# Forming the plain matrix' high and low parts by rows in the first pair, and loading both for the square

**Profiler page.** The page is one execution under the profiler, slowest core; times in us unless marked ns, Lnnn a source line. Parts: engine busy times, 40 slices in busy tenths (PEclk is TensorE's granted clock), DMA queues, the critical chain, the costliest instruction groups (busy, mean ns, idle before and its releaser), DMA issues.

```text
span 866.8 us, 14954 instructions
## 1 busy us (share of the span) xinstructions
PE 848.0 (98%) x6119; PEld 796.0 (92%) x6119; DVE 560.0 (65%) x1374; ACT 287.4 (33%) x588; POOL 180.0 (21%) x238
## 2 busy tenths in 40 slices
PE   8999999999999989999999999999999999999996
PEld 7999999989888889999999999999988889888885
DVE  4567589999899985777686769551433343335555
ACT  5142625364161342425443544352123223210000
POOL 4134325241242430231022102210110000002222
PEclk9999999999999989999999999999999999999999
DMA  7532323164667497100210000000950000490123
GB/s 268 133 135 111 134 98 123 50 218 172 241 225 278 170 298 200 50 26 2 73 48 28 2 1 2 1 2 1 261 130 0 1 1 1 116 251 23 29 70 97
DMA packets 80595, 88.09 MB, mean 102 GB/s; under 512 B 3760, under 2 KB 68336, under 8 KB 79504
## 3 DMA queue, kind: packets, MB, share of 16 engines
q1 hardware_dynamic: 70144, 53.32, 21.1%
q0 software_dynamic: 9664, 33.69, 11.0%
q10 hardware_dynamic: 720, 0.13, 0.1%
HBM read 54.53 MB, written 32.60 MB: 101 GB/s over the span
## 4 chain that ended last, share of the span: by engine, by line
PE 77%; DVE 15%; ACT 4%; DMA 2%; issue 1%; POOL 1%; POOLq 0%; SPq 0%; DVEq 0%; ACTq 0%
PE ring L748 16%; PE ring L646 11%; PE ring L772 10%; PE ring L809 9%; PE att L697 9%; PE ring L717 3%; DVE r_plain L1330 3%; DVE r_plain L1333 3%; PE ring L711 3%; DVE unwanted_plain L1311 2%; PE ring L607 2%; PE ring L673 2%; PE ring L784 2%; PE ring L655 2%; PE ring L795 2%
## 5 line engine op out<-in xcount | busy, mean ns | idle before, releaser
L748 PE MATMUL ring<-r,at_hi 128*128 128x256 f32 x1024 | 194.0, 290 | 3.1 <-DMA at_hi<-plain_kept 3.1
L748 PEld LDWEIGHTS ring<-r,at_hi 128*128 128x128 f32 x1024 | 160.7, 194 | 3.3 <-DMA at_hi<-plain_kept 3.3
L748 PE MATMUL ring<-r,at_lo 128*128 128x256 f32 x512 | 145.9, 285 | 0.0
L697 PE MATMUL att<-h_ext_plain,r_plain 128*128 128x129 f32 x1024 | 122.2, 276 | 1.9 <-ACT r_plain L1035 1.6
L697 PEld LDWEIGHTS att<-h_ext_plain,r_plain 128*128 128x128 f32 x1024 | 118.2, 192 | 3.5 <-ACT r_plain L1035 3.0
L1035 ACT ACTIVATE r_plain<-r_plain,e_d 128x1024 f32<-128x1024 f32 x64 | 73.4, 1150 | 102.6 <-DVE r_plain L1333 102.6
L748 PEld LDWEIGHTS ring<-r,at_lo 128*128 128x128 f32 x512 | 98.9, 193 | 0.0
L646 PE MATMUL ring<-r,at_hi 128*128 128x256 f32 x512 | 94.3, 286 | 1.3 <-DVE xq L1292 1.1
L1613 POOL TENSOR_TENSOR neg_m<-mv,minus_t 128x8 f32<-128x8 f32 x24 | 13.0, 540 | 360.3 <-DVE mv L1360 173.1
L1311 DVE CUSTOM_DVE_ANT_0 unwanted_plain<-r_plain 128x1024 bf16<-128x1024 bf16 x64 | 84.5, 1321 | 1.4
L772 PE MATMUL ring<-at_hi,r 128*128 128x512 f32 x256 | 82.2, 395 | 0.4
(11 more groups left out here) (152 smaller groups left out, 1452.3 us busy)
## 6 DMA issues: line engine op xcount, KB each, us to landing
r_plain<-shift_row SPq DMA_DIRECT2D x8, 1024.0 KB, 5.6
plain_kept<-r POOLq DMA_DIRECT2D x16, 512.0 KB, 4.6
square_kept<-r POOLq DMA_DIRECT2D x32, 256.0 KB, 3.6
r_plain<-in_adj_dram SPq DMA_DIRECT2D x8, 512.0 KB, 8.7
transposed_kept<-at_hi POOLq DMA_DIRECT2D x8, 512.0 KB, 4.4
transposed_kept<-at_lo POOLq DMA_DIRECT2D x8, 512.0 KB, 5.0
r_plain<-dst_row SPq DMA_DIRECT2D x8, 512.0 KB, 4.1
r_plain<-in_adj_dram POOLq DMA_DIRECT2D x8, 512.0 KB, 5.8
```

What stands on the lines that cost most here:

```text
L697: last = nc.tensor.matmul(att[:, k0, k * (D + 1):(k + 1) * (D + 1)], pt(g)[:, (b0 + k) * P:(b0 + k + 1) * P], h_ext[:, b % S, jb, :], star ...
L748: nc.tensor.matmul(ring[:, b, 0:S * D], a[:, jb, ib * P:(ib + 1) * P], z(hop, lo)[:, jb, :], start=(jb == 0 and n == 0), stop=False)
```

**Timings so far.**

| | us |
|---|---|
| median of 3 runs | 864.97 (864.69 to 866.09) |
| the profiled execution, its time | 868.83 |
| the profiled execution, its span | 866.8 |
| PE busy in it | 848.0 (98%) |
| DVE busy | 560.0 (65%) |
| ACT busy | 287.4 (33%) |
| POOL busy | 180.0 (21%) |

**Reference program.**

```python
# layer 0: relation
res = si[:, :, None] + sj[:, None, :] + adj[None] * w_r + g_b      # si = x @ w_i, sj = x @ w_j
x = layernorm(x + einsum('bij,bjd->bid', res, x) @ weight + bias)
# layer 1: attention, masked by adj > 0
h = x @ w
e = leaky_relu((h @ a_src)[:, :, None] + (h @ a_dst)[:, None, :], 0.2)
x = layernorm(x + softmax(where(adj > 0, e, -inf)) @ h)
# layer 2: Chebyshev hops with the transposed matrix: x1 = adj^T x, x2 = 2 adj^T x1 - x
x = layernorm(x + relu(stack(x, x1, x2, x1, x2) @ Theta1 + bias))
# layer 3: x, adj x, adj^2 x, adj^3 x, twice, into one product with weight_1
x = layernorm(x + einsum('bnik,iok->bno', x_all, weight_1))
```

**Patch.** The first pair now forms the parts of the plain matrix from the blocks of rows that are staged there: ScalarE rounds block n into one of two buffers in `r2`, VectorE subtracts in place over the staged block, and SyncE stores both to `plain_kept`, now in the matrix' own layout. The load of pair 2 of x is issued after the fourth block and that of pair 3 after the eighth. The order of masks, subtractions and row readings in VectorE's first pair is new. In the square stage a block is two loads of 512 KB, its high and its low part, and nothing is split or stored there. Readers of the reused buffers wait for the stores.

```diff
--- before.py
+++ after.py
@@ -54,7 +54,6 @@
     x_v = x.rearrange("b (ib p) d -> b p ib d", p=P)
     out_v = out.rearrange("b (ib p) d -> b p ib d", p=P)
     adj_v = adj.rearrange("(nb p) w -> nb p w", p=P)
-    adj_c = adj.rearrange("(nb p) (wb c) -> wb p nb c", p=P, c=P)
 
     at_kept = nc.dram_tensor("transposed_kept", (2, NB, P, N), F32, kind="Internal").ap()
     plain_kept = nc.dram_tensor("plain_kept", (2, NB, P, N), F32, kind="Internal").ap()
@@ -63,7 +62,7 @@
     dst_row = nc.dram_tensor("dst_row", (B, N), F32, kind="Internal").ap()
     shift_row = nc.dram_tensor("shift_row", (B, 2 * N), F32, kind="Internal").ap()
 
-    plain_cols = plain_kept.rearrange("k nb p (n c) -> k nb p n c", c=P)
+    plain_cols = plain_kept.rearrange("k nb p (wb c) -> k wb p nb c", c=P)
     at_cols = at_kept.rearrange("k nb p (wb c) -> k wb p nb c", c=P)
     sq_cols = sq_kept.rearrange("k nb p (wb c) -> k wb p nb c", c=P)
 
@@ -158,6 +157,14 @@
 
             return (r3, r4)[n // 4][:, (n % 4) * N:(n % 4 + 1) * N]
 
+        def staged_lo(n):
+
+            return (r3r, r4r)[n // 4][:, (n % 4) * N:(n % 4 + 1) * N]
+
+        def staged_hi(n):
+
+            return r2r[:, (n % 2) * N:(n % 2 + 1) * N]
+
         theta_all = r3[:, 0:K_CHEB * D].rearrange("p (k o) -> p k o", o=D)
         conv_all = r3[:, N:N + K_CONV * D]
         v_hi = r0r[:, 0:2 * N].rearrange("p (n s d) -> p n s d", n=NB, s=S)
@@ -188,11 +195,8 @@
         def pt(g):
             return r3[:, (g % TILES) * N:(g % TILES + 1) * N]
 
-        def block_in(jb):
-
-            return (r5, r0)[jb % 2][:, 0:N]
-
         def block_lo(jb):
+
             return (r5r, r0r)[jb % 2][:, 0:N]
 
         def block_hi(jb):
@@ -405,13 +409,14 @@
         nm1_ready = sem("nm1_ready")
         norm1_done = sem("norm1_done")
         block_ready = [sem(f"block_in{k}") for k in range(2)]
-        block_hi_done = sem("block_hi_done")
-        block_lo_done = sem("block_lo_done")
         sq_hi_done = sem("sq_hi_done")
         sq_saved = [sem(f"sq_saved{k}") for k in range(2)]
         plain_in = [sem(f"plain_in{n}") for n in range(NB)]
         plain_lo_in = [sem(f"plain_lo_in{n}") for n in range(NB)]
-        plain_saved = [sem(f"plain_saved{k}") for k in range(2)]
+        plain_hi_done = sem("plain_hi_done")
+        plain_lo_done = sem("plain_lo_done")
+        plain_hi_saved = [sem(f"plain_hi_saved{k}") for k in range(2)]
+        plain_lo_saved = [sem(f"plain_lo_saved{k}") for k in range(NB // 2)]
         z_hi_done = sem("z_hi_done")
         mv2_ready = sem("mv2_ready")
         nm2_ready = sem("nm2_ready")
@@ -435,6 +440,13 @@
         def v_view(bank, n):
             return ring[:, bank, 0:n * (D + 2)].rearrange("p (k c) -> p k c", c=D + 2)
 
+        def wait_plain(engine):
+
+            for k in range(2):
+                engine.wait_ge(plain_hi_saved[k], 16 * NB // 2)
+            for k in range(NB // 2):
+                engine.wait_ge(plain_lo_saved[k], 32)
+
         @block.sync
         def _(sp):
             def load_x(p):
@@ -482,10 +494,17 @@
             for n in range(NB):
                 sp.dma_start(staged(n), adj_v[n]).then_inc(adj_in[n], 16)
             sp.dma_start(bias2[:], b_cheb.partition_broadcast(P)).then_inc(bias_in, 16)
-            for p in range(1, PAIRS):
-                load_x(p)
-            sp.wait_ge(mask_made, NB)
-            sp.wait_ge(unit_ready, place["row", 0, NB - 1] + 1)
+            load_x(1)
+            for n in range(NB):
+                sp.wait_ge(plain_hi_done, n + 1)
+                sp.dma_start(plain_kept[0, n], staged_hi(n).bitcast(F32)).then_inc(plain_hi_saved[n % 2], 16)
+                sp.wait_ge(plain_lo_done, n + 1)
+                sp.dma_start(plain_kept[1, n], staged_lo(n).bitcast(F32)).then_inc(plain_lo_saved[n // 2], 16)
+                if n == 3:
+                    load_x(2)
+            load_x(3)
+            for k in range(2):
+                sp.wait_ge(plain_lo_saved[k], 32)
             sp.dma_start(theta_all, theta.rearrange("(k f) o -> f k o", f=D)).then_inc(theta_in, 16)
             sp.dma_start(conv_all, w_conv.rearrange("i o k -> i (o k)")).then_inc(conv_in, 16)
             dst_to_row(0)
@@ -525,7 +544,8 @@
             sp.wait_ge(unit_ready, place["sq", 2 * NB - 1] + 1)
             sp.wait_ge(at_saved, 32 * NB)
             for n in range(NB):
-                sp.wait_ge(plain_saved[n % 2], 32 * (n // 2 + 1))
+                if n == 0:
+                    wait_plain(sp)
                 sp.dma_start(at_lo[:, :, n * P:(n + 1) * P].bitcast(F32), plain_cols[1, n]).then_inc(plain_lo_in[n], 16)
             shift_to_row(7)
             for b in range(2 * S, B):
@@ -702,7 +722,7 @@
             def square(u):
                 jb, half = u // 2, u % 2
                 if half == 0:
-                    pe.wait_ge(block_lo_done, jb + 1)
+                    pe.wait_ge(block_ready[jb % 2], 32 * (jb // 2 + 1))
                 b = bank("sq", u)
                 hi = block_hi(jb).rearrange("p (n c) -> p n c", n=NB)
                 lo = block_lo(jb).rearrange("p (n c) -> p n c", n=NB)
@@ -952,7 +972,7 @@
         def _(act):
             def copy_x(p, s):
                 if p == 1 and s == 0:
-                    act.wait_ge(mask_made, NB // 2 + 2)
+                    act.wait_ge(plain_lo_saved[2], 32)
                 for half in range(2):
                     u = place["x", p, s, half]
                     act.wait_ge(unit_ready, u + 1)
@@ -995,7 +1015,7 @@
 
             def copy_turn(p, s):
                 if p == 0 and s == 0:
-                    act.wait_ge(mask_made, NB)
+                    act.wait_ge(plain_lo_saved[3], 32)
                 for half in range(2):
                     u = place["turn", p, s, half]
                     act.wait_ge(unit_ready, u + 1)
@@ -1043,9 +1063,12 @@
                                                 scale=rs1[:, s, ib:ib + 1])
                 last.then_inc(norm1_done, 1)
 
-            def block_high(jb):
-                act.wait_ge(block_ready[jb % 2], 16 * (jb // 2 + 1))
-                nc.scalar.activation(block_hi(jb), block_in(jb), ACT.Copy).then_inc(block_hi_done, 1)
+            def plain_high(n):
+                if n >= 2:
+                    act.wait_ge(plain_hi_saved[n % 2], 16 * (n // 2))
+                    act.wait_ge(plain_lo_done, n - 1)
+                act.wait_ge(adj_in[n], 16)
+                nc.scalar.activation(staged_hi(n), staged(n), ACT.Copy).then_inc(plain_hi_done, 1)
 
             def square_high(u):
                 if u >= 2:
@@ -1119,16 +1142,25 @@
             for ib in range(NB):
                 at_high(ib)
                 if ib == 3:
+                    plain_high(0)
+                    plain_high(1)
                     copy_weighted(0)
                     u = place["wt",]
                     act.wait_ge(unit_ready, u + 1)
                     nc.scalar.activation(att_w_t, ring[:, u % RING, 0:P], ACT.Copy).then_inc(freed["a"], 1)
                     act.wait_ge(freed["a"], order[u])
                     act.sem_inc(wt_done, 1)
+                    plain_high(2)
                 if ib == 4:
                     copy_small(w1[:, D:D + 2], 2, "wsd")
                     act.wait_ge(freed["a"], order[place["wsd",]])
                     act.sem_inc(wsd_done, 1)
+                    plain_high(3)
+                if ib == 6:
+                    plain_high(4)
+                    plain_high(5)
+            plain_high(6)
+            plain_high(7)
             copy_x(1, 0)
             copy_x(1, 1)
             for p in range(1, PAIRS):
@@ -1140,7 +1172,6 @@
                 norm0(p - 1, 1)
                 copy_weighted(p)
                 if p == PAIRS - 1:
-                    block_high(0)
                     copy_shift(1)
                 copy_turn(p - 1, 0)
                 norm0(p, 0)
@@ -1173,8 +1204,6 @@
                     copy_dst(B - 1)
                 if u in SQ_SHIFT:
                     copy_shift(SQ_SHIFT[u])
-                if u % 2 == 0 and u // 2 + 1 < NB:
-                    block_high(u // 2 + 1)
                 for t in SQ_TILES.get(u + 1, ()):
                     expo(t)
                 if u == 7:
@@ -1360,10 +1389,13 @@
                     last = nc.vector.bn_aggr(mv1[:, s, ib, :], stats1[:, ib, :])
                 last.then_inc(mv1_ready, 1)
 
-            def block_low(jb):
-                dve.wait_ge(block_hi_done, jb + 1)
-                nc.vector.tensor_tensor(block_lo(jb), block_in(jb), block_hi(jb).bitcast(F32),
-                                        ALU.subtract).then_inc(block_lo_done, 1)
+            def plain_low(n):
+
+                dve.wait_ge(plain_hi_done, n + 1)
+                dve.wait_ge(mask_made, n + 1)
+                dve.wait_ge(unit_ready, place["at", n, 1] + 1)
+                nc.vector.tensor_tensor(staged_lo(n), staged(n), staged_hi(n).bitcast(F32),
+                                        ALU.subtract).then_inc(plain_lo_done, 1)
 
```

(36 more changed lines are left out.)

**Estimate beforehand.** The prediction took TensorE to bound the kernel nearly everywhere. First-pair delays of 2 + 3 + 2 us, less 1 us in the square stage, gave +6 us: 871.0 us, 8 in 10 between 866.5 and 875.5 us.

**Outcome.** New time over old: 1.0101, so slower.

| | us |
|---|---|
| before, median of 4 runs | 865.53 (864.69 to 866.24) |
| after, median of 4 runs | 873.47 (873.41 to 876.29) |
| ratio after / before | 1.0101, 95% interval 1.0084 to 1.0117 |
| the profiled execution after: time, span | 873.41, 871.6 |

The kernel became slower by 7.9 us.

What follows compares the result with a forecast made beforehand.

Steps and rivals of the forecast that it cites:

- Three subtractions and masks ahead of the first row sum: First pair: they precede the sum at 30.0 us; with the third rounding behind copies, it slips by about 2 us.
- The fourth rounding behind a small copy: First pair: VectorE would sit from about 34.6 to 39.4 us, row 2's reading slips 3 us, TensorE waits for its bank.
- The last two subtractions ahead of pair 1's value parts: End of first pair: two subtractions of 1.2 us precede the value parts at 58.2 us, costing another 2 us.
- the bank ring: First pair, 20 to 62 us: TensorE, VectorE and ScalarE work in a tight ring of five banks.
- The square stage gives back 1 us at most: Square stage, about 178 to 302 us: relieving VectorE can return at most TensorE's only wait there, 0.9 us.
- 0.9 us wait for an exponential: Square stage: TensorE's only wait, taken as the most that relieving VectorE can give back.
- the 3.1 us wait for the first block of the plain matrix: After the squares: TensorE's wait for the first plain block, 3.1 us, was said to stay.

**Why the prediction was right.**

The change moved the splitting of the plain matrix (eight roundings on ScalarE, eight subtractions on VectorE) from the square stage, where TensorE did not wait for it, into the first pair, where it does. **The main cause of the slowdown is where these instructions stand in two lists that are worked through in order.** With the parts left out and every store and load of the change kept, the kernel took 863.30 us against 873.47 us, so the sixteen instructions cost 10.2 us in all. With the parts kept and only five of them moved (two roundings earlier, three subtractions later) it took 865.32 us, the same as before (ratio 0.9999, 0.9988 to 1.0010): 8.2 of the 10.2 us are their place. The 8 MB of stores and the double loads by themselves cost nothing that shows: with both, and without the parts, the kernel was 1.8 us faster than before.

The forecast was 871.0 us in 866.5 to 875.5, 6 us more than before; it came to 873.47 us, 7.9 us more. Below, the lag is how much later than before TensorE starts the same matmul. Point by point:

- *Three subtractions and masks ahead of the first row sum, 2 us.* The sum ran at 31.86 instead of 30.01 us and TensorE began row 2 1.8 us later. Right. The reason given, that the third rounding stands behind copies that wait for TensorE, was half of it: placed ahead of them, the rounding waited until 27.8 us for the store of the first high part out of its buffer, and TensorE's wait fell only from 3.05 to 1.8 us.
- *The fourth rounding behind a small copy, 3 us.* VectorE idled 5.57 us before that subtraction, and TensorE waited 2.3 + 1.0 us for banks where it had waited 0.3. The lag went from 1.84 to 5.01 us, by 3.2 us. Right. With this rounding alone moved ahead of the copy the waits were 0.3 us again and the kernel took 868.95 us, 4.5 us less; 3.2 us of that are these waits by the trace, and what the rest was is not shown.
- *The last two subtractions ahead of pair 1's value parts, 2 us.* The lag went from 7.8 to 9.9 us there. Right.
- *Missed: the sixth subtraction.* In VectorE's list it stands ahead of the reading of row 5, whose bank row 6 needs; TensorE waited 1.45 us, and the lag grew by 1.3 us. The prediction looked for the places that hurt by VectorE's idle time and did not count the bank ring here, though the list has this subtraction in the same position as the fourth. Moving this one and the last two later was worth 3.6 us (868.96 to 865.32 us), against 1.3 + 2.0 us in the trace.
- *Missed: the clock.* Behind the bank waits the granted clock fell to its lower level for 3.4 us (0.57 over 45 to 49 us), and row 4 took about 1.5 us more.
- *The square stage gives back 1 us at most.* With the stores kept and no parts formed, the kernel was 1.8 us faster than before. The term was too small, and its place was other than thought. In that run's trace the lag at the end of the stage was -0.4 us, and TensorE's 0.9 us wait for an exponential, which the prediction had priced, was still there. The rest came behind the stage, where VectorE's backlog had held up its reading of the last unit, GpSimd's store of it, and with that the issue of the plain matrix' loads, which in that run went out at 304.76 instead of 306.71 us. The prediction had said that the 3.1 us wait for the first block of the plain matrix stays; in the trace after it is 0.8 us, and with the parts left out it is gone.

The terms as measured: 1.8 + 3.2 + 1.5 + 1.3 + 2.1 - 1.8 = +8.1 us, against 7.9 us measured; the first five are steps of the lag in one pair of traces, the last is a difference of medians. The prediction's +6 us lacked 2.8 us of the two missed terms and had 0.8 us too little for what comes back. The mechanism and the three places were right by reasoning. That the total lay only 1.9 us off is in part luck, since the two kinds of error work against each other, and the range of 9 us was wide enough for both.

That the two traces differ by 4.8 us only comes from the traced execution of before: it took 868.83 us, 3.3 us above its kernel's median, with a 3.1 us wait for the plain matrix and a stretch at half clock that cost 2.3 us.

**What to carry to other kernels.**

When work is moved to another stage, its busy time there says little. Write both engines' lists of the new stage side by side and ask for each new instruction what stands behind it in its own list, and what stands ahead of its producer in the producer's list: 1.2 us of arithmetic held VectorE for 5.6 us because its input was formed behind a copy that waited for TensorE. Idle time of an engine can be used only if the input is there by then; placing two producers ahead of waits and three consumers behind urgent readings took the same arithmetic from 7.9 us to nothing.

An engine that TensorE does not wait for in a stage can still be worth relieving if a queue that issues the next stage's loads hangs on its last result: here those loads went out 1.95 us earlier.

**What the runs showed of the hardware that was not expected.**

A short wait of TensorE can cost more than its length. Behind waits of 3.3 us in sum, the granted clock was at its lower level (1.2 GHz) for 3.4 us, and 24 matmuls ran in 4 us where 36 ran just after. In other traces a stretch of 3.4 us came behind a wait of 3.05 us (the fourth rounding moved earlier) or of 2.0 us (the subtractions moved later too), and one of 6.8 us with a wait of 3.1 us (the kernel before). Behind the 3.05 us wait at 29.8 to 32.9 us in the kernel after the change, and behind a wait of 1.8 us with the third and fourth roundings moved earlier, none came. So the same wait in the same place may or may not be followed by one. Single executions of one kernel seem to differ through it: of 19 runs of the kernel before, the ten with a granted clock of 0.998 had a median of 864.75 us and the seven with 0.996 one of 865.89 us. But one with 0.997 took 868.37 us, so the clock isn't all of the spread.
